# A four-layer graph kernel: its first part, from the loads to the first gather, reordered

**Profile.** How to read it: one execution, slowest core, us unless ns; L and a number is a source line. 1 busy time by engine, 2 the same in 40 slices (tenths; PEclk the granted TensorE clock), 3 DMA queues, 4 the chain that set the end, 5 groups by cost and what they waited for, 6 DMA issues and landing times.

```text
span 1829.7 us, 26895 instructions
## 1 busy us (share of the span) xinstructions
PE 1423.5 (78%) x6853; PEld 1174.2 (64%) x6853; DVE 1072.0 (59%) x4279; ACT 711.2 (39%) x2069; POOL 1071.2 (59%) x865
## 2 busy tenths in 40 slices
PE   3588878888887848887878888787766754779997
PEld 2566667676676736766667666666655643577886
DVE  6566787888888765555545545544544425465234
ACT  0345657576574731422322332332232222633222
POOL 1177777777777500688888888888888881000000
PEclk9868887798788869998999899899888876969999
DMA  5544444444444300466666666666666668120000
GB/s 152 154 121 123 125 121 124 122 119 122 125 125 119 103 0 1 54 71 72 70 70 72 70 72 70 72 70 72 71 71 71 71 72 236 41 80 16 15 15 28
DMA packets 127203, 154.64 MB, mean 85 GB/s; under 512 B 22317, under 2 KB 110259, under 8 KB 127060
## 3 DMA queue, kind: packets, MB, share of 16 engines
q0 software_dynamic: 80192, 111.01, 37.7%
q1 hardware_dynamic: 46868, 41.97, 7.3%
HBM read 79.73 MB, written 73.18 MB: 84 GB/s over the span
## 4 chain that ended last, share of the span: by engine, by line
issue 31%; PE 30%; DVE 15%; DMA 12%; POOL 4%; ACT 3%; DVEq 3%; SPq 1%; POOLq 0%; ACTq 0%
DMA sum<-R,rowid 9%; PE PS L998 9%; DVE R L1468 5%; PE PS L1168 5%; PE PS L1178 5%; POOL sum L590 3%; PE PS L1103 3%; DVE ht L1594 2%; DMA ht<-htab,gat 2%; PE PS L1012 1%; PE PS L1138 1%; PE PS L1091 1%; PE PS L953 1%; DVEq L1468 1%; POOL ht L574 1%
## 5 line engine op out<-in xcount | busy, mean ns | idle before, releaser
L590 POOL DMA_INDIRECT sum<-R,rowid x416 | 647.0, 1555 | 236.7 <-ACT R L790 109.2
L574 POOL DMA_INDIRECT ht<-htab,gat x416 | 410.6, 987 | 150.5 <-issue 109.0
L1091 PE MATMUL PS<-XN,R 128*128 x832 | 248.3, 450 | 171.3 <-ACT R L779 171.1
L998 PE MATMUL PS<-ht,R 128*128 128x260 f32 x832 | 285.0, 502 | 60.0 <-DVE ht L1594 59.2
L790 ACT ACTIVATE R<-PS 128x512 f32<-128x512 f32 x208 | 124.2, 597 | 524.3 <-DMA sum<-R,rowid 499.9
L1091 PEld LDWEIGHTS PS<-XN,R 128*128 128x128 f32 x832 | 175.3, 220 | 229.0 <-issue 202.1
L1622 DVE TENSOR_TENSOR xc<-PS,key 128x512 f32<-128x512 f32 x104 | 71.9, 692 | 354.2 <-PE PS L1042 354.1
L998 PEld LDWEIGHTS PS<-ht,R 128*128 128x128 f32 x832 | 197.3, 249 | 116.6 <-DVE ht L1594 77.9
L708 ACT ACTIVATE ht<-ht 128x64 f32<-128x64 f32 x832 | 210.0, 335 | 3.4
L1468 DVE TENSOR_TENSOR R<-PS,R 128x260 f32 x416 | 177.7, 427 | 34.2 <-PE PS L998 19.5
L1042 PEld LDWEIGHTS PS<-ident,key 128*128 128x128 f32 x832 | 129.9, 222 | 9.4 <-issue 0.4
(11 more groups left out here) (302 smaller groups left out, 1986.8 us busy)
## 6 DMA issues: line engine op xcount, KB each, us to landing
sum<-zero SPq DMA_DIRECT2D x26, 384.0 KB
ht<-htab,gat POOLq DMA_INDIRECT x416
sum<-R,rowid POOLq DMA_INDIRECT x416, 3.8
R<-sum SPq DMA_DIRECT2D x9, 640.0 KB, 9.5
R<-in_L_ffn_W_dram SPq DMA_DIRECT2D x2, 2048.0 KB, 10.4
ht<-sum SPq DMA_DIRECT2D x6, 640.0 KB, 9.5
htab<-R SPq DMA_DIRECT2D x5, 650.0 KB, 6.8
X<-in_x_dram SPq DMA_DIRECT2D x1, 3072.0 KB
```

Source lines behind the costliest of these rows:

```text
L574: pool.indirect_dma_start(G[j][:, u, :], None, htab, bass.IndirectOffsetOnAxis(ap=gat[j][:, u:u + 1], axis=0)).then_inc(gathered[j], 16)
L590: pool.indirect_dma_start(sum1, bass.IndirectOffsetOnAxis(ap=rowid[b % RING][:, u:u + 1], axis=0), M[b % 2][:, u, :], None, compute_op=ALU ...
L998: pe.matmul(PS[:, 4 + u, 0:MSG], edge_node[j][:, u, :], G[j][:, u, :], start=True, stop=True).then_inc(s["tile_summed"], 1)
L1091: mm = pe.matmul(sum_slot(u), node_src[h][:, u, :], XN[:, ds(t[u], 1), :], start=True, stop=True)
```

**Starting point.**

| what | value |
|---|---|
| median of 3 runs | 1834.73 us |
| the profiled execution | 1831.44 us, span 1829.7 us |
| first gather of the loop (GpSimd, L574) | starts at 90.74 us |
| weight columns (VectorE, L1286 and L1287) | 8 instructions, 1.7 + 1.7 us, from 16.03 us |
| check of the order (VectorE, L1264 and L1265) | 1.07 + 0.69 us |
| statistics of x (VectorE, L1199) | 25 of 415 ns, from 23.85 us |
| normalised tiles (VectorE, L1220) | 25 of 414 ns, from 36.29 us |
| tile list back from memory, first match (VectorE, L1456) | 91.55 us |
| TensorE / VectorE / ScalarE / GpSimd busy over the span | 78% / 59% / 39% / 59% |

**Task.**

```python
def first_layer(x, src, dst):                       # x: (3125, 256)
    xn = (x - mean(x)) / sqrt(var(x) + 1e-05)       # layer norm of each node
    src = concatenate([src, arange(n)])             # a loop at each node
    dst = concatenate([dst, arange(n)])
    h = (xn @ W).reshape(n, H, F)                   # H = 4 heads, F = 64
    a_src = sum(h * att_src[None], axis=-1)
    a_dst = sum(h * att_dst[None], axis=-1)
    e = leaky_relu(a_src[src] + a_dst[dst], 0.2)
    ex = exp(e - segment_max(e, dst)[dst])
    alpha = ex / (segment_sum(ex, dst)[dst] + 1e-16)
    out = segment_sum(h[src] * alpha[..., None], dst) + bias
    y = layer_norm(out + xn) * gamma + beta
    return x + relu(y)
# then: an FFN for the top half of the nodes, a second graph layer
# (scatter-add over the same edges, two linear layers with batch norm),
# and an FFN with 2 of 8 experts
```

**Modification.** ScalarE's own queue issues x in one transfer for each chunk (the last in two) from the start, and SyncE issues the projection's weights ahead of the edge lists. Statistics, scales and normalisation run by chunk in three groups (chunk 0; 1 and 2; 3 and 4); VectorE normalises three tiles and ScalarE the other 22, between its copies. The first item of each tile comes from the first edge of each record row and one matmul, the ranked lists from three matmuls with a permutation matrix instead of broadcast products, and the tile list from matmuls straight into one row instead of a trip through memory. The 32 small matmuls that counted rows are gone. The table is stored as each chunk is kept, the last chunk in three and two tiles, and the FFN weights are issued after it. GpSimd clears only the last group of each edge list.

```diff
+NORMS = ((0, 1), (1, 3), (3, NC))
+DVE_NORMS = 3
+STORES = tuple((c * TC, (c + 1) * TC) for c in range(NC - 1)) + (((NC - 1) * TC, NT - 2), (NT - 2, NT))
 # SyncE
-            sp.wait_ge(s["idx_clear"], 4)
-            for a, t, at in ((dst, dstI, 0), (dst, dst_nextI, 1), (src, srcI, 0), (edge_weight, ewI, 0)):
...
             sp.dma_start(wext[:, :, 0:D], g0_W.rearrange("(k p) n -> p k n", p=P)).then_inc(s["watt_in"], 16)
...
-            sp.wait_ge(s["dve"], 1)
-            sp.dma_start(X[:, 0:NT - 1, :], nodes(x[0:(NT - 1) * P, :])).then_inc(s["x_in"], 16)
-            sp.dma_start(X[0:TAIL, NT - 1, :], x[(NT - 1) * P:N, :]).then_inc(s["x_in"], 16)
+            for pair, q in ((((dst, dstI, 0), (dst, dst_nextI, 1)), "dst_in"), (((src, srcI, 0), (edge_weight, ewI, 0)), "src_in")):
...
-            sp.wait_ge(s["got_in"], 16 * GROUPS)
-            sp.dma_start(w1s[:, :, :], f0_w1.rearrange("(k p) n -> p k n", p=P)).then_inc(s["f0w_in"], 16)
-            sp.dma_start(w2s[:, :, :], f0_w2.rearrange("(k p) n -> p k n", p=P)).then_inc(s["f0w_in"], 16)
...
-            for c in range(NC):
-                sp.wait_ge(s["proj_kept"], (c + 1) * TC)
-                sp.dma_start(nodes(htab[c * CW:(c + 1) * CW, :]),
-                             HN[:, c * TC:(c + 1) * TC, 0:MSG]).then_inc(s["h_stored"], 16)
-            sp.wait_ge(s["tileT_ready"], 1)
-            sp.dma_start(ttab.rearrange("(g p) -> g p", p=P), tileT[:, :]).then_inc(s["tiles_stored"], 16)
-            sp.wait_ge(s["tiles_stored"], 16)
-            sp.dma_start(tiles[:, :], ttab.rearrange("(o c) -> o c", o=1)).then_inc(s["tiles_in"], 16)
+            for lo, hi in STORES:
+                sp.wait_ge(s["proj_kept"], hi)
+                sp.dma_start(nodes(htab[lo * P:hi * P, :]), HN[:, lo:hi, 0:MSG]).then_inc(s["h_stored"], 16)
+            sp.wait_ge(s["got_in"], 16 * GROUPS)
+            sp.dma_start(w1s[:, :, :], f0_w1.rearrange("(k p) n -> p k n", p=P)).then_inc(s["f0w_in"], 16)
+            sp.dma_start(w2s[:, :, :], f0_w2.rearrange("(k p) n -> p k n", p=P)).then_inc(s["f0w_in"], 16)
 # GpSimd
-            pool.wait_ge(s["h_stored"], 16 * NC)
+            pool.wait_ge(s["h_stored"], 16 * len(STORES))
 # ScalarE
-            std()
+            for c in range(NC - 1):
+                act.dma_start(X[:, c * TC:(c + 1) * TC, :], nodes(x[c * CW:(c + 1) * CW, :])).then_inc(x_in[c], 16)
+            act.dma_start(X[:, NT - TC:NT - 1, :], nodes(x[(NT - TC) * P:(NT - 1) * P, :])).then_inc(x_in[NC - 1], 16)
+            act.wait_ge(s["dve"], 1)
+            act.dma_start(X[0:TAIL, NT - 1, :], x[(NT - 1) * P:N, :]).then_inc(x_in[NC - 1], 16)
+            act.preload_act_table(ACT.Sqrt)
+            act.wait_ge(s["src_in"], 16 * 6)
+            act.activation(rec[:, :, :, 0], srcI, ACT.Copy).then_inc(s["rec_ready"], 1)
+            act.activation(rec[:, :, :, 2], ewI, ACT.Copy).then_inc(s["rec_ready"], 1)
...
+            def norm_tiles(lo, hi, g):
+                act.wait_ge(s["norm_scaled"], g + 1)
+                for t in range(lo, hi):
+                    act.activation(XN[:, t, :], X[:, t, :], ACT.Identity, bias=t1[:, t:t + 1],
+                                   scale=rstd[:, t:t + 1]).then_inc(s["norm_done"], 1)
+
+            norm_std(0)
+            norm_tiles(DVE_NORMS, TC, 0)
             turned(0, "px_read", "px_ready", pxt[0])
+            norm_std(1)
+            norm_tiles(TC, 2 * TC, 1)
             for i in range(NC):
-                if i < NC - 1:
-                    turned(i + 1, "px_read", "px_ready", pxt[(i + 1) % 2], (s["proj_done"], i * TC) if i else None)
                 for u in range(TC):
+                    if i == 1 and u == 3:
+                        norm_std(2)
+                    if u == 3 and i < NC - 1:
+                        turned(i + 1, "px_read", "px_ready", pxt[(i + 1) % 2], (s["proj_done"], i * TC) if i else None)
                     act.wait_ge(s["proj_done"], i * TC + u + 1)
                     act.activation(HN[:, i * TC + u, :], PS[:, 3 + u, 0:MSG + HEADS], ACT.Copy).then_inc(s["proj_kept"], 1)
+                if i + 2 < NC:
+                    norm_tiles((i + 2) * TC, (i + 3) * TC, 1 if i == 0 else 2)
 # TensorE
-            pe.wait_ge(s["at_least_ready"], 1)
...
+            def order_tiles():
+                pe.wait_ge(s["proj_kept"], TC)
+                pe.wait_ge(s["flag_ready"], 1)
...
+                pe.wait_ge(s["perm_cols"], 1)
+                for j, col in enumerate((own[0:NT, 1:2], number[0:NT, 0:1], own[0:NT, 2:3])):
+                    mm = pe.matmul(PS[:, 7, 64 + j * 32:64 + j * 32 + NT], col.to_broadcast([NT, P]), perm_mat[0:NT, :],
+                                   start=True, stop=True)
+                mm.then_inc(s["perm_done"], 1)
...
             for i in range(NC):
-                if i < NC - 1:
-                    turn_x(i + 1)
                 pe.wait_ge(s["px_ready"], i + 1)
                 for u in range(TC):
+                    if u == 3 and i < NC - 1:
+                        turn_x(i + 1)
+                    if i == 1 and u == 1:
+                        order_tiles()
...
+                    if i == 1 and u == TC - 1:
+                        pe.wait_ge(s["perm_kept"], 1)
...
-            pe.transpose(PS[0:GROUPS, 3, 0:P], item_tile[:, :], ident[:, :]).then_inc(s["tileT_done"], 1)
+            for g in range(GROUPS):
+                mm = pe.matmul(PS[0:1, 3, g * P:(g + 1) * P], item_tile[:, g:g + 1], ident[:, :], start=True, stop=True)
+            mm.then_inc(s["tiles_turned"], 1)
 # VectorE
+            def norm_chunks(g):
+                lo, hi = NORMS[g][0] * TC, NORMS[g][1] * TC
+                for c in range(*NORMS[g]):
+                    v.wait_ge(x_in[c], 32 if c == NC - 1 else 16)
+                    for u in range(TC):
+                        stats(tile(X), c * TC + u)
+                scales(lo, hi)
+                v.scalar_tensor_tensor(out=t1[:, lo:hi], in0=mean[:, lo:hi], scalar=-1.0, in1=rstd[:, lo:hi], op0=ALU.mult,
+                                       op1=ALU.mult).then_inc(s["norm_scaled"], 1)
+
+            norm_chunks(0)
+            for t in range(DVE_NORMS):
+                v.tensor_scalar(XN[:, t, :], X[:, t, :], mean[:, t:t + 1], rstd[:, t:t + 1], ALU.subtract,
+                                ALU.mult).then_inc(s["norm_done"], 1)
...
+            norm_chunks(1)
...
-            scales()
-            apply(tile(X), tile(XN))
...
             rank_tiles()
+            norm_chunks(2)
             order_tiles()
             order_items()
...
-            v.wait_ge(s["tileT_done"], 1)
-            v.tensor_copy(tileT[:, :], PS[0:GROUPS, 3, 0:P]).then_inc(s["tileT_ready"], 1)
-
+            v.wait_ge(s["tiles_turned"], 1)
+            v.tensor_copy(tiles[:, :], PS[0:1, 3, :]).then_inc(s["tiles_ready"], 1)
```

More of the change, by code:

```diff
@@ L132, in build @@
         etab = nc.dram_tensor("etab", [BUCKETED + ITEMS, P * FIELDS], F32).ap()
-        ttab = nc.dram_tensor("ttab", [GROUPS * P], I32).ap()
         sum1 = nc.dram_tensor("sum1", [TABLES * ROWS, D], F32).ap()
@@ L219, in build @@
         number = sb("number", [P, GROUPS])
-        first = sb("first", [P, GROUPS])
-        f1t, f2t = sb("f1t", [P, GROUPS]), sb("f2t", [P, GROUPS])
+        f1t = sb("f1t", [P, GROUPS])
+        own = sb("own", [P, 4])
+        perm_mat = sb("perm_mat", [P, NT])
         item_row = sb("item_row", [P, GROUPS])
@@ L225, in build @@
         item_node = sb("item_node", [P, GROUPS])
-        tileT = sb("tileT", [GROUPS, P], I32)
         unsorted = sb("unsorted", [P, 2])
@@ L340, in posts_left @@
             return [(NC - 1, at) for at in range(NBATCH - safe_after(TURNS[NC - 1][1]), 8 + 3 * (TURNS[NC - 1][1] - TURNS[NC - 1][0]))]
[L343 to L346, removed]
+        names = """idx_clear dst_in src_in watt_in vec_in f0w_in gw_in r1_in zero_set zeroed ones_set ident_set
+            const_set iota_set dve stat centered var_ready std_ready norm_scaled norm_done xc_ready xt_read xt_ready wext_ready
+            rec_ready order_max order_known flag_ready item_row_ready rec_stored got_in
+            dloc_ready fields_turned fields_kept tiles_turned tiles_ready
             bucket bucket_counted bucket_summed place_ready put_set put_done
@@ L349, in build @@
             table_added node_stat px_read px_ready fx_read fx_ready
-            begin_counted begin_known begin_kept perm_ready rank_hits rank_counts rank_ties rank_tied
+            begin_counted begin_known begin_kept perm_cols perm_done perm_kept perm_ready rank_hits rank_counts rank_ties rank_tied
             post_den post_heads post_added post_lines post_scaled post_xs post_x post_turned post_kept f_hid f_kept f_y f_x f_stat f_scaled f_norm
@@ L358, in build @@
         s = {n: sem(n) for n in names}
+        x_in = [sem(f"x_in{c}") for c in range(NC)]
         gathered = [sem(f"gathered{j}") for j in range(RING)]
@@ L413, in _ @@
```

(172 more changed lines are left out.)

24 lines of the change are left out of this document (2 added, 22 removed).

**Estimate beforehand.** The prediction took a serial prologue before the gather loop as the bound: first gather from 90.74 to near 59 us, 32 us, less about 1 us for weights, gives 31 us, so 1804 us (1797 to 1813 us).

**Outcome.** Faster: a run takes 1.1% less time than it did.

The changed kernel takes 1813.57 us (median of 4 runs, 1813.17 to 1816.34) against 1833.61 us before (median of 4 runs): a ratio of 0.989, 95% interval 0.9875 to 0.9904, or 20.0 us faster. The forecast was 31 us. The table sets events of the two traces side by side; starts are in us from the start of the span.

The account below looks back on a forecast made before the run.

Parts of the forecast that it names:

- The step that failed: First gather to loop: the gather waits only for the staged indices, near 59 us, and all later stages shift with it.
- The early store: Table store before the gather: chunks stored as kept, two tiles remaining after the last, so the store no longer ends last.
- The mis-sized term: Start of the gather loop: near 59 us instead of 90.74 us, 32 us earlier.
- The tail behind the last kept tile: Between projection and first gather: staged indices ready 4.3 us after the last copy, as before (71.11 to 75.34 us).
- The projection: Before the gathers: starts near 25 us instead of 44.08 us, 19 us earlier; its 27 us pace stays or loses 2 us.
- The third wait: VectorE's matching: the tile list no longer goes through memory, waited for until 91.55 us; no separate gain given.
- The rival: Gather loop: lower clock after shorter idling, 6% slower over 560 us, 34 us back, 1838 us; slower overall given 0.03.
- The 1 us set aside for the weights' traffic: First gathers: the weights' 2 MB now share the queues with them, costing about 1 us of the gain.

**Why the prediction was wrong.**

The direction was right, and so was the path: the first part was a serial prologue, and what its end was shortened by passed through to the end of the kernel. The size was not, 20.0 us for 31 us, and 1813.57 us lies just above the stated range.

**The main cause.** The second gather, from which the loop runs on undisturbed, starts at 72.34 us instead of 92.02 us: 19.7 us earlier, about the measured 20.0 us. The first gather starts 26.5 us earlier. The 6.8 us between the two are one instruction: VectorE's multiplication of 6.81 us that starts the sums of the first layer. It used to lie ahead of the gathers while these waited for the stored table; with the store out of the way GpSimd starts its first gather at 64.24 us, VectorE its multiplication at 64.37 us, and the gather takes 7.79 us for 0.97 us. With the multiplication left out it took 0.98 us, and the second gather started 1.28 us after it instead of 8.10 us; with 2 MB of weights moved out of its way it still took 7.79 us. So the multiplication holds GpSimd, not the traffic. The rows show this; the totals, 24.0 us of gain without the multiplication and 20.0 us with it, have intervals that overlap. The Trainium skill says in "SBUF — State Buffer", section "Who interferes with whom", that a VectorE instruction with two inputs in SBUF contends with a GpSimd instruction that reads SBUF. The trace agrees: the multiplication has both inputs in SBUF, the gather reads its indices there, and it ended 0.85 us after the multiplication. That they meet at a shared port of SBUF is the Trainium skill's account; the runs show only that the one waits for the other. The section "SBUF: two separate sides" of that page of the Trainium skill gives the port to whichever of the two starts first, for its whole instruction. Here the gather's row starts 0.13 us ahead of the multiplication's, and it was held all the same, and with the multiplication cut into five the gather was held through all five, 8.06 us; there the measurement decides.

**The step that failed** is the one from the first gather to the loop: the forecast said that the gather, no longer behind the store, waits for the staged indices, and that all later stages shift with it. The first gather did move up to the indices, but no term stood for what VectorE does at that moment. The kernel before shows it: the indices were staged at 75.34 us and the multiplication began at 75.47 us, both right behind ScalarE's exponentials at 75.15 us. To move the gather up to the indices is to move it onto the multiplication.

**The early store** is the part of the change that stores the table as it is kept, ahead of the FFN weights; the forecast gave it the whole wait of the gather for the store. With the store put back behind the weights the second gather starts 3.6 us later as things are (75.91 for 72.34 us), and the kernel gained 14.9 us for 20.0 us. With the multiplication left out of both it starts 12.0 us later (75.97 for 63.97 us), and the kernel gained 16.9 us for 24.0 us. So what the early store brings depends on where the multiplication lies.

**The mis-sized term** is the first gather's own start, 64.24 us for the 59 us forecast. With the 6.8 us of the multiplication it accounts for the whole outcome: 90.74 less 59 is 31.7 us, and less 5.2 and 6.8 us that leaves the 19.7 us of the second gather. The tail behind the last kept tile was right: the indices are staged 4.2 us after the last copy begins (59.05 to 63.27 us), as before (71.11 to 75.34 us), against an estimate of 4.3 us, and the gather follows 0.97 us later. The projection was not. It started at 26.82 us and not near 25 us, because its first turn came at 23.04 us and not at about 20 us. VectorE waited 1.69 us for an index row of GpSimd, which itself sat idle for 11.96 us without a cause in the profile; in all seven kernels with the new first part the first turn comes 7.3 us after GpSimd begins that row (at 15.53 to 17.02 us). Then the projection took 32.2 us to its last copy (26.82 to 59.05 us), not 27 to 29 us. Its start 1.8 us late and the 3.2 us beyond 29 us are nearly all of the gather's 5.2 us. The two traces give the parts of what the projection takes beyond the 27.0 us of before, by chance 5.2 us too:

- about 1.5 us from a slower start. The first three tiles took 5.62 us, later ones 2.83 us (2.8 us lost); before, the first five took 5.91 us where later ones took 4.62 us (1.3 us lost);
- 1.3 us from one more turn inside the stretch, since the second chunk's turn used to lie ahead of it;
- 1.3 us (36.40 to 37.66 us) for the three matmuls that order the tiles and the wait ahead of them;
- about 1.1 us from ScalarE: the chunks that wait for its normalisations take 5.8 to 6.0 us instead of 5.5 us. It normalises five tiles in 2.55 us, 0.51 us each where 0.4 us was assumed.

With matmuls of ones put on TensorE ahead of its first turn, the stretch from that turn to the last kept tile was 2.0 us shorter; the other parts were read from the traces and not tried one by one. The third wait that the change takes away, the tile list's trip through memory, went as forecast: VectorE's matching begins at 62.81 us instead of 91.55 us. What that is worth by itself was not tried.

**The rival**, a lower clock in the loop that would take back 34 us, did not come: granted 0.81 at the loop's start for 0.78 before, and 541.9 us from the second to the last gather for 540.6 us. The 1 us set aside for the weights' traffic can't be seen: issuing them later gave 21.7 us instead of 20.0 us, with intervals that overlap.

**What to carry to other kernels.**

Before moving a GpSimd transfer forward, look up what VectorE will be doing at its new time: a wait that is taken away may have kept the two apart, and a long VectorE instruction on two SBUF operands can take the gain back without appearing as a releaser in any row. A lone gather that takes several times its median is the sign; compare the longest with the median of its group. And when work is handed to another engine between that engine's copies, price it at that engine's rate and count what it delays: here ScalarE's 2.55 us a chunk stands in the chain that ended last, and the projection took about 1.1 us longer for it.

**What the runs showed of the hardware that was not expected.**

- A GpSimd gather that meets VectorE's multiplication of 6.81 us ends 0.85 us after it (71.18 to 72.03 us), and 0.85 us after the last of five back-to-back pieces of it (70.06 to 70.91 us). The record gathers beside VectorE's bias additions, about 1.4 us each and back to back, took 2.45, 2.16 and 1.10 us and got through in between: in the kernel after, the second and the third each began during an addition and ended 0.83 us after the end of that one (49.88 for 49.05 us, 51.28 for 50.45 us). Why those get in and the gather beside five short multiplications does not is open.
- TensorE's rows grant a clock of 1.00 from 26.8 to 32.4 us in the kernel after, while a matmul of 264 columns takes twice what it takes later (5.62 us for 12, then 2.83 us for 12), the pace of 1.2 GHz to that of 2.4 GHz. TensorE had done nothing for 5.58 us before its first turn. With matmuls put ahead, the first turn ran at full pace and the granted clock fell to 0.53 after it.
